# Two graph attention layers by gathered edges: the normalised nodes written once to a table in HBM and gathered from there, in four sets of 128 rows

## What was changed

A first stage now reads `x` once, in 8 chunks of 4 tiles, normalises it, and writes the rows, with 16 scores each (projections on both halves of `a`), to a table `htab` in each core's HBM; PE sums the normalised rows for the mean from the same tiles. Layer 0 gathers rows and scores of neighbours from the table. The search and the sort go by 128 adjacency rows at a time: the first set is sorted during the first stage, the second after it, the other two during the main loop. There are four sets of nine groups; a softmax runs once a set, on 72 partitions (group and head), by scans over the lanes. Keys and values are gathered into a ring of 14 tiles. The sums of `v` go from POOL to PE, their loads stand behind the first lanes' sums. The outputs are waited for in the last block, and each engine loads the counter ahead of its last steps. The diff, cut to its core:

```diff
+GS = 9
+NB = [14] * 7 + [15, 15]
...
+TRIO = 3
+NTRIO = GS // TRIO
...
+CH = 4
...
-                def transpose_h(q):
-                    for g in range(QG):
-                        n = q * QG + g
-                        pe.wait_ge(h_done, n + 1)
-                        transposes(("h", n), lambda c: xr[:, q % RING, g, c * P:(c + 1) * P])
...
-                def scores0(q):
...
-                    for g in range(QG):
-                        pe.matmul(sc0[:, g * P:(g + 1) * P], other0[:, (q % 2) * QG + g].rearrange("p b h -> p (b h)"),
-                                  owner_bf[:, set_of(q), :], start=g == 0, stop=False)
-                    for c in range(ND):
-                        last = pe.matmul(sc0, wrep[:, 1, c].rearrange("p b h -> p (b h)"), hT[:, c, :], start=False,
-                                         stop=c == ND - 1)
-                    last.then_inc(sc0_done, 1)
...
-                    pool.tensor_tensor(x_sum[:], x_sum[:], xa[:, c % 2], ALU.add).then_inc(x_added, 1)
-                    pool.wait_ge(va_in[c % 2], 16 * (c // 2 + 1))
-                    if c:
-                        pool.wait_ge(v_added, c)
-                    pool.tensor_tensor(v_sum[:], v_sum[:], va[:, c % 2], ALU.add).then_inc(v_added, 1)
...
+                def transpose_h(q, j):
+                    pe.wait_ge(x_h, q * CH + j + 1)
+                    transposes(("h", q, j), lambda c: xa[:, q % XA, j, c * P:(c + 1) * P])
...
+                def node_strips(q):
...
+                    bank = tb.take(pe, ("ss", q))
+                    for c in range(ND):
+                        last = pe.matmul(bank[c * 32:(c + 1) * 32, :], wa[:, c, :], hT[:, q % 2, c, :], start=True,
+                                         stop=True, tile_position=(0, c * 32))
+                    last.then_inc(strips, 1)
...
+                def sum_tiles(tiles, first, last_one, signal):
+                    for t, tile in enumerate(tiles):
+                        for c in range(ND):
+                            last = pe.matmul(acc[c * 32:(c + 1) * 32, 0:P], share32[:], tile[:, c * P:(c + 1) * P],
+                                             start=first and t == 0, stop=last_one and t == CH - 1,
+                                             tile_position=(0, c * 32), skip_group_check=True)
+                    last.then_inc(signal, 1)
...
+                def scores0(s):
+                    pe.wait_ge(prep0, 2 * s + 2)
+                    bank = tr.take(pe, ("e0", s))[0:GH, 0:P]
+                    pe.matmul(bank, fd72[:].rearrange("p g h -> p (g h)"), ident, start=True, stop=False)
+                    pe.matmul(bank, fs72[:].rearrange("p g h -> p (g h)"), owner[:, s, :], start=False, stop=False)
+                    pe.matmul(bank, bconst("padrow"), tail[:, s, :], start=False, stop=True).then_inc(done["e0"], 1)
...
+                def sum0(s, g):
+                    n = s * GS + g
+                    if g in (0, PIECES[1][0], PIECES[2][0]):
+                        pe.wait_ge(a0_done, s * len(PIECES) + piece_of(g) + 1)
+                    pe.wait_ge(h_in[g], 16 * (s + 1))
+                    if n >= 2:
+                        pe.wait_ge(aggT_done[n % 2], n // 2)
+                    for c in range(ND):
+                        w_ = H * NB[g]
+                        last = pe.matmul(agg[n % 2][:, c * P:c * P + w_], xl[:, g, c * P:(c + 1) * P], a0[:, g, :, 0:NB[g]],
+                                         start=True, stop=True)
+                    last.then_inc(agg_done, 1)
...
+                project_a()
+                for q in range(NCHUNK):
...
+                    transpose_h(q, 0)
+                    if q:
+                        node_strips(q - 1)
...
+                    sum_h(q)
+                node_strips(NCHUNK - 1)
+                node_scores(NCHUNK - 1)
+                degrees(1)
+                sort_rows(1)
+                offsets(1)
+                edges(1)
+                lanes_by_row(1)
+                for j in range(NTRIO):
+                    strip_masks(1, j)
+                scores0(0)
+                back(0, 0)
...
+                for p in range(RT):
+                    s1, s2, sort = p - 1, p - 2, p + 2
+                    has1, has2, sorts, more = s1 >= 0, s2 >= 0, sort < RT, p + 1 < RT
+                    for g in range(GS):
...
+                    for g in range(GS):
+                        if has1:
+                            transpose_k(s1, g)
+                            if g:
+                                product(s1, g - 1)
...
+                def load_x(q):
+                    if q >= XA:
+                        sp.wait_ge(x_used, q - XA + 1)
+                        sp.wait_ge(h_out[q - XA], 16)
+                    sp.dma_start(xa[:, q % XA], x_t[:, q * CH:(q + 1) * CH, :]).then_inc(x_in[q % XA], 16)
...
+                load_x(0)
+                sp.dma_start(wT, wt.rearrange("(k p) d -> p k d", p=P)).then_inc(wt_in, 16)
+                sp.dma_start(acol_sb[:], acol.rearrange("p (k s) -> p k s", k=ND)).then_inc(wt_in, 16)
+                load_adj(0)
+                load_x(1)
+                sp.dma_start(cb[:], bconsts).then_inc(bconsts_in, 16)
+                sp.dma_start(base_sb[:], base).then_inc(bconsts_in, 16)
+                load_x(2)
+                load_x(3)
+                for q in range(NCHUNK):
+                    sp.wait_ge(x_h, CH * (q + 1))
+                    sp.dma_start(htab_t[:, q * CH:(q + 1) * CH, 0:D], xa[:, q % XA]).then_inc(h_out[q], 16)
+                    if q >= 2:
+                        store_scores(q - 2)
+                    if 1 <= q and q - 1 + XA < NCHUNK:
+                        load_x(q - 1 + XA)
+                    if q == 4:
+                        load_adj(1)
+                store_scores(NCHUNK - 2)
+                store_scores(NCHUNK - 1)
+                sp.wait_ge(prep0, 1)
                 sp.dma_start(w_sb[:], w.rearrange("(c p) n -> p c n", p=P)).then_inc(w_in, 16)
+                load_adj(2)
+                load_adj(3)
+                for q in range(NCHUNK):
+                    if q == 0:
+                        sp.wait_ge(mask_done, RT)
+                    if q >= 2:
+                        sp.wait_ge(va_used, q - 1)
+                    sp.dma_start(va[:, q % 2], kv_t[:, q * CH:(q + 1) * CH, 1, :]).then_inc(va_in[q % 2], 16)
+                sp.wait_ge(flags_done, 1)
+                flag["sp"] = sp.value_load(n_flagged[:])
...
+                def gather_h(s, g):
+                    if s:
+                        pool.wait_ge(agg_done, (s - 1) * GS + g + 1)
+                    pool.indirect_dma_start(xl[:, g, :], None, htab, bass.IndirectOffsetOnAxis(idx[:, s, g:g + 1], 0)
+                                            ).then_inc(h_in[g], 16)
...
+                gather_rows(0)
+                pool.wait_ge(idx_done, 1)
+                for q in range(NCHUNK):
+                    pool.wait_ge(h_out[q], 16)
+                pool.wait_ge(score_out, 16 * NCHUNK)
+                gather_own(0)
                 for g in range(GS):
+                    gather_h(0, g)
                 gather_rows(1)
+                pool.wait_ge(idx_done, 2)
+                pool.wait_ge(x_used, NCHUNK)
+                pool.wait_ge(done["wa"], 1)
+                pool.wait_ge(mask_done, 2)
+                for p in range(RT - 1):
+                    s = p + 1
+                    if p:
+                        gather_rows(s)
+                        pool.wait_ge(idx_done, s + 1)
+                    gather_own(s)
+                    for g in range(GS):
+                        gather_h(s, g)
+                    for n in ((range(KR), (), range(KR, KR + GS))[p]):
+                        gather_kv(n // GS, n % GS)
+                for n in range(KR + GS, RT * GS):
+                    gather_kv(n // GS, n % GS)
+                for s in range(RT):
+                    store(s)
...
+                def node_statistics(q):
+                    dve.wait_ge(x_in[q % XA], 16 * (q // XA + 1))
+                    for t in range(CH):
+                        last = dve.bn_stats(stx[:, q % 2, t, :], xa[:, q % XA, t, :])
...
+                def segment_max(e, s, scores):
+
+                    link(dve.tensor_tensor_scan(e[:, 1, :], cut[:, s, 0, :], scores, -BIG, ALU.add, ALU.max))
+                    link(dve.tensor_tensor_scan(e[:, 2, ::-1], cut[:, s, 1, ::-1], e[:, 1, ::-1], -BIG, ALU.add, ALU.max))
+
+                def segment_share(e, s, layer):
+
+                    dve.wait_ge(exp_done[layer], s + 1)
+                    link(dve.tensor_tensor_scan(e[:, 2, :], keep[:, s, 0, :], e[:, 1, :], 0.0, ALU.mult, ALU.add))
+                    link(dve.tensor_tensor_scan(e[:, 0, ::-1], keep[:, s, 1, ::-1], e[:, 2, ::-1], 0.0, ALU.mult, ALU.max))
+                    link(dve.reciprocal(e[:, 2, :], e[:, 0, :]))
+                    dve.tensor_tensor(e[:, 0, :], e[:, 1, :], e[:, 2, :], ALU.mult).then_inc(att_done[layer], 1)
...
```

(211 more changed lines are left out.)

1941 lines of the change are left out of this document (872 added, 1069 removed).

## The computation

```python
h = jnp.maximum(_layernorm(x, axis=-1), 0.0)
# layer 0
hp = jnp.einsum('nd,hdf->hnf', h, W)
f_src = jnp.einsum('hnf,hf->hn', hp, a_src)
f_dst = jnp.einsum('hnf,hf->hn', hp, a_dst)
e = jax.nn.leaky_relu(f_src[:, :, None] + f_dst[:, None, :], ALPHA)
e = jnp.where(adj[None] > 0, e, NEG_FILL)
att = jax.nn.softmax(e, axis=-1)
x = x + jax.nn.elu(heads_side_by_side(jnp.einsum('hij,hjf->hif', att, hp)))
# layer 1
h = jnp.maximum(_layernorm(x, axis=-1), 0.0)
scores = jnp.einsum('hnd,hmd->hnm', q * SCALE, k)   # q: heads of h, k: heads of x2
scores = jnp.where(adj > 0, scores, NEG_FILL)
attn = jax.nn.softmax(scores, axis=-1)
x = x + heads_side_by_side(jnp.einsum('hnm,hmd->hnd', attn, vv))
```

## Where the time went without the edit

| what | before |
| --- | --- |
| time, median of 3 runs | 416.2 us (414.7 to 416.31) |
| span of the profiled execution, slowest core | 412.3 us |
| spans of all cores in it | 378.7 to 412.3 us |
| PE busy | 228.6 us (55%) |
| DVE busy | 227.0 us (55%) |
| ACT busy | 209.2 us (51%) |
| POOL busy | 178.1 us (43%) |
| moved by DMA | 58.60 MB, mean 142 GB/s |

### One profiled run, no edit

One profiled execution on the slowest core, in us unless ns is written; L12 is line 12 of the kernel. 1 busy time (PEld: TensorE's weight loads), 2 busy tenths in 40 slices (PEclk: granted clock), 3 DMA queues, 4 the chain that ended last, 5 costly groups with the idle time before them and its releaser, 6 DMA issues.

```text
span 412.3 us, 6690 instructions; the slowest of 8 cores (378.7 to 412.3 us)
## 1 busy us (share of the span) xinstructions
PE 228.6 (55%) x1907; PEld 170.7 (41%) x1907; DVE 227.0 (55%) x582; ACT 209.2 (51%) x564; POOL 178.1 (43%) x148
## 2 busy tenths in 40 slices
PE   0000014311537585975968867678788799776600
PEld 0000013300227372944747546357565567544500
DVE  0389866400487586767656867468773524133420
ACT  1466921300256656685647886476864424446200
POOL 6403635775008384844644836656355402000010
PEclk9999999999976878789869989969989989669865
DMA  8999004899403627361575573764440601400000
GB/s 228 324 330 329 27 1 116 209 264 305 150 1 105 202 77 231 94 213 46 156 238 172 166 248 102 213 219 107 153 154 14 211 4 39 167 23 2 2 36 6
DMA packets 19002, 58.60 MB, mean 142 GB/s; under 512 B 1996, under 2 KB 1996, under 8 KB 18448
## 3 DMA queue, kind: packets, MB, share of 16 engines
q0 software_dynamic: 8864, 30.68, 23.6%
q1 hardware_dynamic: 10096, 27.44, 21.8%
HBM read 57.06 MB, written 1.31 MB: 142 GB/s over the span
## 4 chain that ended last, share of the span: by engine, by line
PE 33%; issue 19%; DVE 18%; ACT 15%; DMA 5%; another core or an unknown queue 4%; DVEq 1%; ACTq 0%; POOL 0%; SPq 0%; POOLq 0%
PE psum L1192 8%; PE psum L1270 7%; PE psum L1285 5%; DMA ring<-in_adj 4%; PE psum L1298 4%; PE psum L1345 2%; ACT p L1058 2%; ACT xa L1089 2%; ACT ring L1001 2%; DVE nm L747 2%; ACT kT L953 2%; DVE aggT L579 1%; PE psum L1373 1%; DVE hT L408 1%
## 5 line engine op out<-in xcount | busy, mean ns | idle before, releaser
L1192 PE MATMUL psum<-cst,ring 128*128 128x128 f32 x288 | 56.3, 340 | 44.2 <-issue 19.3
L493 POOL TENSOR_TENSOR x_sum<-x_sum,xa 128x1024 f32<-128x1024 f32 x16 | 37.7, 2354 | 81.4 <-ACT xa L1089 81.4
L1192 PEld LDWEIGHTS psum<-cst,ring 128*128 128x128 f32 x288 | 40.5, 174 | 58.4 <-issue 57.9
L484 POOL DMA_INDIRECT ring<-in_kv,idx x36 | 34.3, 953 | 45.3 <-PE psum L1325 31.8
L1270 PE MATMUL psum<-a,ring 128*128 128x128 f32 x288 | 40.9, 304 | 16.0 <-DVE a L715 9.3
L1270 PEld LDWEIGHTS psum<-a,ring 128*128 128x128 f32 x288 | 38.3, 215 | 18.9 <-issue 18.7
L475 POOL DMA_INDIRECT ring<-in_x,idx x36 | 34.9, 968 | 12.6 <-issue 8.1
L497 POOL TENSOR_TENSOR v_sum<-v_sum,va 128x1024 f32<-128x1024 f32 x16 | 37.8, 2360 | 0.0
L1285 PE MATMUL psum<-hT,wrep 128*128 128x512 f32 x72 | 34.2, 619 | 0.0
L408 DVE COPY hT<-psum 128x512 f32<-128x512 f32 x18 | 12.4, 690 | 33.6 <-issue 15.5
L953 ACT ACTIVATE kT<-psum 128x512 f32<-128x512 f32 x36 | 20.7, 595 | 17.2 <-PE psum L1192 12.1
(11 more groups left out here) (186 smaller groups left out, 507.3 us busy)
## 6 DMA issues: line engine op xcount, KB each, us to landing
ring<-in_adj SPq DMA_DIRECT2D x4, 2048.0 KB, 16.7
xa<-in_x SPq DMA_DIRECT2D x16, 512.0 KB, 3.8
va<-in_kv SPq DMA_DIRECT2D x16, 512.0 KB, 4.2
w_sb<-in_w SPq DMA_DIRECT2D x1, 1024.0 KB, 17.7
cst<-in_consts SPq DMA_DIRECT2D x1, 681.0 KB, 4.7
ring<-in_x,idx POOLq DMA_INDIRECT x36
ring<-in_kv,idx POOLq DMA_INDIRECT x36
v_sum<-in_a SPq DMA_DIRECT2D x1, 512.0 KB, 18.6
```

Of the source, the lines that this page charges most:

```text
L484: pool.indirect_dma_start(kvr[:, q % RING, g].rearrange("p k d -> p (k d)"), None, kv, bass.IndirectOffsetOnAxis(at, 0)).then_inc(kv_in[q ...
L493: pool.tensor_tensor(x_sum[:], x_sum[:], xa[:, c % 2], ALU.add).then_inc(x_added, 1)
L1192: last = pe.transpose(bank[:, c * P:(c + 1) * P], of(c), ident)
```

## Expected

Before, the order of waits set the loop; after, DMA bounds the table stage, and DVE and DMA each set. Start 118, four sets 156, last layer 1 38, end 10: 322, plus 3 for span against time, 325 us (298 to 356).

## Measured

The edit saved 8.6% of the run time.

The changed kernel takes 381.1 us, median of 6 runs (377.3 to 389.5), beside 415.95 us before: a ratio of 0.914 (95% interval 0.906 to 0.921). The forecast was 325 us and a range of 298 to 356: the direction was right, the size was not. In some executions the cores of one die run at a lower granted clock and take a few per cent longer; the medians here hold such executions too, while the profiled one is the fastest of its kernel or within 1% of it.

What follows compares the result with a forecast made beforehand.

Steps and rivals of the forecast that it cites:

- The change takes work out of the chains: Main loop: normalising falls from 68 tiles to 32, 36 gathered tiles lose transposes and score products, POOL loses 75 us of adding.
- The table's stage: Serial stage before any layer-0 lane: 23 MB at 267 GB/s, 86 us; ACT needs less, an estimated 55 us.
- gathers and second sort: After the table: gathers of about 1 us each and DVE's second sort, with 8 searches of 0.69 us.
- First weights: End of the start: first layer-0 weights ready near 118 us, where the old kernel reached steady work at 125.
- The first round of the loop: First of four sets in the main loop: 30 us, because it has no layer 1.
- The later rounds: Sets after the first: 42 us each with waits, from DVE some 38 us and 10 MB of DMA, also 38 us.
- The fourth round and the last layer 1: End of the main loop: 42 us for the last set, then 38 us for its layer 1 alone.
- The end: Almost workless 395 to 413 us: early count load and outputs awaited elsewhere leave 10 of these 18 us.
- The forecast's rival, a halved DMA rate: Eight cores' tables halve the DMA rate: table stage 160 us, each set 55, about 425 us; slower was given 0.05.

## Afterwards

### Why the forecast had the direction and missed the size

**The main cause of the gain.** The kernel became 35 us faster (415.95 to 381.1) because its main loop, from the first layer-0 weights to the last store, shrank from 271.0 to 231.4 us on the slowest core, while the start grew from 125.5 to 134.1 us and the end shrank from 15.8 to 13.6. The largest piece of the loop's 40 us is that the means of `x` and `v` left it. With the means alone taken out of the old kernel its loop took 244.0 us, 27 less, its start stayed (123.5), and the whole took 386.1 us, 29 less. In the new kernel the normalised rows for the mean of `x` come from the table's stage, so the loop has no statistics, normalising or loads of `x` chunks any more. It keeps the loads of `v`, whose sums PE now makes, so the 27 us are what the means cost the old loop, and what their rest costs the new one wasn't measured.

The other die gives the same order with other sizes. Its loop shrank from 262.8 to 208.6 us, 54 less. Taking the means out of the old kernel gave 32 of them (230.8), and taking the normalising, transposes and score products of the gathered tiles out as well gave 9 more (221.9); on the slower die that second step gave nothing (245.9 against 244.0). What is left, 13 to 15 us on both dies, was not isolated: a softmax once a set instead of once a quad, four sets instead of nine quads, and 14-row groups, against two sets' search and sort, which moved into the loop.

**"The change takes work out of the chains" was half right.** The forecast named two kinds of work: the means (normalising of 32 tiles, POOL's additions), and the 36 gathered tiles' normalising, transposes and score products. The first held, as shown above. The second did not while the means were in the loop: with exactly that work removed, the old kernel took 384.9 us, 30 less, but on the slowest core all of it before the first weights (94.7 instead of 125.5 us); its eight quads took 204.6 us against 204.9, and on the other die 208.3 against 202.1. Of the gain in the start, 12 us came on both dies; the rest fits a stall of the old start, told below, that nearly went with it (the first weights of the two dies were 25 us apart before and 6 us apart in this run). The new kernel keeps neither: it pays for the table there. Why the loop doesn't respond is argued from its windows: waits fill the freed time, PE is idle for longer, and its granted clock falls from 0.88 to 0.71, so that what is left of its work runs slower.

**The table's stage: 86 us forecast, 107 measured.** The forecast took 23 MB at the 267 GB/s of a stretch of nothing but gathers. The bytes were right and the rate was not: 23.7 MB had moved by 103 us, at 237 GB/s to 40 us and 226 after. The table was written and the first gather from it issued at 107.4 us. The DMA share was 0.75 and 0.77, so it wasn't the only bound: each chunk of four tiles also went through statistics on DVE, normalising on ACT, transposes and sums on PE and the store, and the statistics of the eight chunks start from 15.5 to 88.1 us, 10 us apart on average. What set that pace was not isolated. The step behind it, gathers and second sort, was forecast at 32 us and took 27. First weights: 134.1 us against 118.

**The first round of the loop: 30 us forecast, 61 measured. This is the largest miss.** The forecast saw that round as short because it has no layer 1. It did not follow DVE's order through it. On the changed kernel's timeline DVE sat idle for 26 us until the first projection, then ended layer 0, waited for a mask, and searched and sorted the third set for 18 us before it turned to the second set's weights. With that sort moved into the idle 26 us, and the load and the mask that it needs moved ahead for it, the round took 46.7 us instead of 60.7 and the kernel 371.0 us instead of 381.1; in the profiled executions the last store was issued at 350.8 us instead of 365.5. So 14 of the 31 us were this order, and they lasted to the end. The other 17 were not isolated. What is left of the round is a chain in which DVE waits for PE and ACT and not for transfers: 31 us from the first weights to the copy of the first projection and 16 from there to the next weights. PE ran at 0.70 of full clock in the changed kernel's round and at 0.76 with the sort moved.

**The later rounds: 42 us each forecast, 56 and 44 measured.** The forecast priced a set by DVE and by DMA, 38 us each, added 4 us of waits, and gave no figure for PE. Measured, DVE was busy for 28.1 and 17.3 us of these two rounds and PE, the busiest, for 43.0 and 37.4. So PE's work and the waits between the engines are the terms that were missing, and DVE's was too large. A part of the second round is PE's clock. The same 72 matmuls of a set's sums (columns: PE and weight-load busy, clock, DMA share, GB/s), one line a set:

```profile
134.00:151.00 17.00, 12.11 (x72) 11.72 (x72) 0.77 0.78 234
195.00:214.00 19.00, 12.97 (x72) 12.58 (x72) 0.68 0.65 187
241.00:257.00 16.00, 11.07 (x72) 10.19 (x72) 0.82 0.50 143
289.00:299.00 10.00, 8.72 (x72) 8.42 (x72) 1.00 0.16 61
```

A set's sums are busy for 13.0 us at 0.68 and 8.7 at 1.00 of full clock, 4 us apart; the second round was 14 us too long, and the rest of it was not isolated. The granted clock had been 0.50 from 180 to 200 us, after PE had been busy for 1.2 us of the 20 before. The fourth round and the last layer 1 together took 70 us where 80 were forecast, the one term that was too long.

**The end: 10 us forecast, 13.6 measured.** Before, 15.8 us went by after the last store was issued. Loading the counter early and waiting for the outputs elsewhere is worth at most those 2 us.

**The forecast's rival, a halved DMA rate, didn't come.** While the tables were written DMA moved 226 to 237 GB/s, and from 134 to 195 us 237. What the forecast left out altogether was the old kernel's start: on one die its engines stood for about 25 us between 79 and 107 us. With three gathers in flight instead of a burst of 29 the old kernel's first weights came at 101 us on both dies and it took 403.1 us (0.971 of before, 0.960 to 0.983). So part of what the new kernel is compared with was a stall: against the old kernel without it the new one is 22 us faster and not 35. The forecast set the new start against the late 125 us without asking why they were late, and so far its direction had help from luck. On the other die, where the old start had no stall (100.5 us), the new start is 33 us later, and the gain there, 380.2 to 356.0 us by the dies' medians, comes in spite of it.

Summed over the slowest core the misses are +21 and -5 for the first weights, +31, +14 and +2 for three rounds, -10 for the last with its layer 1, and +4 for the end: 57 us, the way from the 322 us of the sum to a span of 379.1.

### What to carry to other kernels

Before you price work that a change removes, ask in which stage it ends last: removing the work on gathered tiles gave 30 us in the start and nothing in the loop, while removing the means, which I had taken for work beside the chain of waits, gave 27 us in the loop. Price every engine in a round, the one that ends up busiest above all, and the waits between them. For a rewritten loop, walk the order of each in-order engine through the first round, where there is nothing yet to hide behind; here that would have shown an idle 26 us ahead of an 18 us sort. Where engines stand still with their inputs there while a burst of gathers drains, try fewer gathers in flight, and look at both dies: here it gave 25 us in one die's start and cost 13 to 15 us behind it on both.

### What was not expected of the hardware

- 29 gathers issued in a row (about 10.7 MB, 273 GB/s from 78 to 108 us) held PE, DVE and ACT of one die for some 25 us, with their inputs there; on the other die nothing of the kind showed in the same run, with 288 GB/s in the same stretch. Three in flight removed it. That the engines waited for their own next instructions is an inference: no row names the wait, only `issue` and `remote`. The Trainium skill, Runtime: NRT & Kernel Launch, section Instruction fetch mechanics, says that a sequencer fetches its next block of instructions through a DMA queue of its own and that the cost is mostly hidden; if that is what waited, the 25 us here are not hidden, and the measurement decides. The profile does show two instruction queues, with 17 and 25 packets on that core. The Trainium skill, DMA: Bandwidth & Descriptors, section Queues, rings and completion order, adds that a DMA engine takes its queues in turn, a packet at a time, by which such a fetch would stand behind gather packets; no run here separates the two.
- In the old loop without the means, 26 us of PE work could be removed for no time on the slower die, with the granted clock lower in its place: PE busy 149 us of 184 at 0.91, and 123 us of 186 at 0.78. On the other die 30 us of PE work gave 9 us: 147 of 174 at 0.91, and 117 of 164 at 0.78.
- A gather of 128 rows cost POOL about 0.94 us of issue at two widths: 945 ns for rows of 2112 bytes, 939 ns for 4096.
